# A selective scan: which quarter of a chunk GpSimd's product goes to, and where TensorE turns its rows

## The diff under test

One product that GpSimd made for slot 9 (third quarter) is now made for slot 3 (first quarter), and VectorE makes that of slot 9 in place of that of slot 3. The four products delta*u of the next chunk come after the multiplication by C of slots 5, 6, 7 and 9, no longer 6, 7, 9 and 10. On TensorE the turn of the rows of B stands at the head of slot 11, no longer at its end, and the four turns of delta*u at the head of slots 12 to 15, no longer behind their second addition.

```diff
     LAG = 2
     B_G = [0, 2]
     PE_G = [1, 3]
-    POOL_Q = (9, 11)
+    POOL_Q = (3, 11)
     DVE_Q = [q for q in range(Q) if q // ND in B_G and q not in POOL_Q]
-    DU_AT = {6: 0, 7: 1, 9: 2, 10: 3}
+    DU_AT = {5: 0, 6: 1, 7: 2, 9: 3}
...
                 for T in range(NT + LAG):
                     c, q, g, d = of(T)
                     for n in range(GN):
+                        if T < NT and c + 1 < NC and n == 0:
+                            if q == 11:
+                                turn_rows(c + 1)
+                            elif q >= 12:
+                                turn_du(c + 1, q - 12)
                         if T < NT and kind(T) == "PE":
                             turn_back(T, n)
                         if T >= LAG:
                             add_state(T - LAG, n)
-                        if T < NT and c + 1 < NC:
-                            if q == 11 and n == 3:
-                                turn_rows(c + 1)
-                            elif q >= 12 and n == 1:
-                                turn_du(c + 1, q - 12)
```

## The computation

```python
deltaA = jnp.exp(jnp.einsum('bld,dn->bldn', delta, A))
dBu = jnp.einsum('bld,bln,bld->bldn', delta, Bm, u)

def step(state, inp):
    dA_t, dBu_t, C_t = inp
    state = dA_t * state + dBu_t
    y_t = jnp.einsum('bdn,bn->bd', state, C_t)
    return (state, y_t)
...
y = ys.transpose(1, 0, 2) + u * D_param
y = y * jax.nn.silu(z)
```

## Baseline

| what | value |
|---|---|
| time, median of 3 runs | 3592.21 us (3585.02 to 3593.65) |
| the profiled execution: its time | 3585.74 us |
| its span | 3583.9 us |
| VectorE busy | 2656.9 us (74%) |
| TensorE busy | 3083.9 us (86%) |
| ScalarE busy | 2033.9 us (57%) |
| GpSimd busy | 1013.5 us (28%) |
| scans (L645), 512 of them | 326.2 + 308.6 us, 1278 and 1266 ns each |
| multiplication by C (L529), 128 of them | 580.4 us, 4536 ns each |
| addition into PSUM (L691), 1024 records | 552.5 us, 658 ns each |

### One profiled run, no edit

How to read it: one execution, slowest core, us unless ns; L and a number is a source line. 1 busy time by engine, 2 the same in 40 slices (tenths; PEclk the granted TensorE clock), 3 DMA queues, 4 the chain that set the end, 5 groups by cost and what they waited for, 6 DMA issues and landing times. The chain is left out here.

```text
span 3583.9 us, 46729 instructions
## 1 busy us (share of the span) xinstructions
PE 3083.9 (86%) x14616; PEld 1365.2 (38%) x14617; DVE 2656.9 (74%) x4941; ACT 2033.9 (57%) x4072; POOL 1013.5 (28%) x860
## 2 busy tenths in 40 slices
PE   8958778778778689999999999999999997729993
PEld 3324334334335454223333333333333323616662
DVE  6768898888894548888888888998876763613335
ACT  6866666666661134666777777677777765202221
POOL 0018777788873124110011000110000103230003
PEclk9869899898889899999999999999999999759997
DMA  3352344343423136000010001100000002541113
GB/s 145 121 171 77 111 104 105 81 102 89 114 63 124 61 96 179 19 7 13 16 39 19 7 7 38 29 13 7 20 3 3 4 2 68 187 162 32 32 32 103
DMA packets 176451, 233.42 MB, mean 65 GB/s; under 512 B 34946, under 2 KB 112004, under 8 KB 175860
## 3 DMA queue, kind: packets, MB, share of 16 engines
q1 hardware_dynamic: 169732, 208.97, 20.6%
q0 software_dynamic: 6512, 21.89, 1.7%
HBM read 156.76 MB, written 73.66 MB: 64 GB/s over the span
## 5 line engine op out<-in xcount | busy, mean ns | idle before, releaser
L1555 ACT ACTIVATE xt<-s_p 128x512 f32<-128x512 f32 (+3 forms) x2304 | 1114.9, 582 | 483.1 <-PE s_p L1451 481.5
L1577 DVE TENSOR_REDUCE s_mx<-s_p 128x1 f32<-128x512 f32 x1792 | 1096.7, 680 | 170.0 <-PE s_p L1440 169.7
L1440 PE MATMUL s_p<-s_ks,s_qs 96*128 96x512 bf16 (+3 forms) x2304 | 821.7, 366 | 36.3 <-DVE s_mx L1577 27.9
L1451 PE MATMUL s_p<-s_qs,s_ks 99*128 99x512 bf16 (+3 forms) x2304 | 821.6, 365 | 20.4 <-ACT xt L1555 11.0
L691 PE MATMUL s_p_y<-s_hC,ident 128*128 128x512 f32 x1024 | 552.5, 658 | 146.7 <-POOL s_hC L529 146.6
L529 POOL TENSOR_TENSOR s_hC<-s_h,s_rep_c 128x2048 f32<-128x2048 f32 x128 | 580.4, 4536 | 177.8 <-DVE s_h L645 131.0
L1406 POOL TENSOR_SCALAR_AFFINE_SELECT xt<-xt 128x128 f32<-128x128 f32 x512 | 150.7, 294 | 1445.7 <-ACT xt L1555 1420.7
L1470 PE MATMUL s_p_oT<-xt,s_v 128*17 128x512 f32 (+3 forms) x4608 | 517.0, 565 | 0.0
L1440 PEld LDWEIGHTS s_p<-s_ks,s_qs 96*128 96x128 bf16 x2304 | 223.1, 97 | 525.4 <-DVE s_mx L1577 298.3
L645 DVE TENSOR_TENSOR_SCAN s_h<-s_dA,s_state,s_p_op 128x512 f32<-128x512 f32 x256 | 326.2, 1278 | 85.6 <-ACT s_state L572 49.8
L1451 PEld LDWEIGHTS s_p<-s_qs,s_ks 99*128 99x128 bf16 x2304 | 222.1, 97 | 343.6 <-ACT xt L1555 233.5
(11 more groups left out here) (225 smaller groups left out, 2926.7 us busy)
## 6 DMA issues: line engine op xcount, KB each, us to landing
s_rep_c<-bc SPq DMA_DIRECT2D x32, 1024.0 KB, 8.9
s_rep_b<-bc SPq DMA_DIRECT2D x16, 1024.0 KB, 8.5
qk<-s_ks SPq DMA_DIRECT2D x66, 128.0 KB
sz<-s_sz SPq DMA_DIRECT2D x32, 256.0 KB, 2.3
u<-s_u SPq DMA_DIRECT2D x32, 256.0 KB, 2.4
delta<-s_delta SPq DMA_DIRECT2D x32, 256.0 KB, 2.0
s_delta<-delta SPq DMA_DIRECT2D x32, 256.0 KB, 3.0
s_u<-u SPq DMA_DIRECT2D x32, 256.0 KB, 3.5
```

The source lines that it names most:

```text
L1440: mm = nc.tensor.matmul(p[:, 0:w], qs[0:SR, q_slot(ph), hh * TC + i * P:hh * TC + (i + 1) * P], ks[0:SR, k_slot(G, kc), hh * TC:hh * TC + ...
L1451: nc.tensor.matmul(p_2[k % R2B][:, off:TC], ks[0:SR + 3, k_slot(G, g), hh * TC + x * P:hh * TC + (x + 1) * P], qs[0:SR + 3, q_slot(ph), hh ...
L1555: nc.scalar.activation(pt[j % RPQ][:, hh, off:TC], p_2[k % R2B][:, off:TC], ACT.Exp, scale=DH ** -0.5).then_inc(exp_ready, 1)
L1577: nc.vector.reduce_max(mx[:, ph % 2, hh * 4 + i, kc:kc + 1], p_1[n % R1B][:, 0:w], AXX).then_inc(s1_taken, 1)
```

## Forecast, written ahead of the run

VectorE was taken to bound the scan, so only its idle time could shrink. Shorter last-quarter stall less the second-quarter charge: net 4 to 7 us per chunk, 5.5 likely, about 42 us over eight; 3592 - 42 = 3550 us, range 3533 to 3572.

## Measured

The changed kernel takes 3528.89 us (median of 4 runs, 3528.18 to 3529.29) where the kernel before takes 3589.24 us (4 runs, 3585.02 to 3593.65). The profiled execution took 3528.83 us, its span is 3526.9 us (before 3583.9).

A forecast was written before the change was run, and what follows sets the result against it.

The forecast's parts named there:

- a shorter stall before the last quarter: VectorE's idle time before the first scan of the last quarter should fall from 7.79 to 1 to 3.5 us.
- up to 1 us at the entry to the second quarter: GpSimd's product of 4.55 us in the first quarter costs one small delay, set at up to 1 us.
- the earlier multiplication: Third quarter, GpSimd: the tenth slot's multiplication by C comes some 4 us earlier, counted from the end of the eighth slot.
- the product that VectorE now makes itself: Before the last quarter, VectorE takes 2.28 us more in that stretch; its six products per chunk stay six.
- GpSimd's stretch without a gap: Third quarter: from the sixth slot on GpSimd works without a gap through two products of 4.55 us.
- The turn inside the last quarter: Last quarter: the turn of delta*u moves within the slot, whose length stays: 5.17 us of scans, 0.46 us of wait.
- the earlier turn of the rows of B: Before the last quarter: rows of B are turned before TensorE's wait, so ScalarE does not stand (7.52 us before).
- The rival that was feared: Turns waiting for ScalarE's copy delay transpositions about 1.3 us each, 36 us; long stall stays, near 3610 us; slower: 0.05.
- the middle term: Entry to the second quarter: a cost of up to 1 us, set against the gain at the last quarter.

## Review

### Why the prediction was too high

The forecast was 3550 us (3533 to 3572): a gain of 5.5 us in a chunk, made of a shorter stall before the last quarter, less up to 1 us at the entry to the second quarter. Measured were 3528.9 us, 60 us of gain. All of it comes from moving GpSimd's product: with that line alone changed, the kernel went from 3589.0 to 3524.3 us.

**The main cause, the last quarter: foreseen, and right in size.** GpSimd works in order, and in the third quarter it had no slack: two products of 4.55 us, made for VectorE three slots ahead, stood in its queue before the multiplication by C of slot 9. TensorE's addition of that slot stands in front of the transposition that slot 12, the first of the last quarter, needs. With one of the products gone from there the multiplication started 3.6 us sooner, measured from slot 8 (forecast: some 4 us), and VectorE's stall fell from 7.79 to 1.87 us in the chunk that was read (forecast: 1 to 3.5 us), from 53.5 to 10.8 us in all, 5.3 us in a chunk. Of the 5.9 us in that chunk 3.6 are the earlier multiplication, and 2.3 are the product that VectorE now makes itself, in time in which it had waited; the forecast had both. There is some luck in the size: the chunk read for the forecast had one of the longest stalls (7.79 us; the mean of the eight is 6.7), and the stall that was left came out near the low end (mean 1.35 us). Moving only TensorE's turns left the kernel at 3589.7 us. With the product of the third quarter taken from GpSimd and none given to it in the first, so that VectorE makes seven, the changed kernel took 3554.7 us: 34 us of the gain lie in taking the product out of the third quarter, and 26 us in having GpSimd make one in the first.

**Where it failed: the entry to the second quarter.** The prediction charged the product's new place with up to 1 us there. It gained 1.4 us in a chunk instead: in eight chunks a charge of up to 8 us became a gain of 11.1 us (waits of 17.0 us fell to 5.9). That is most of the 18 us by which the gain passed the forecast. I looked at GpSimd's slack, found the delay small, and counted delay as cost; I did not read what TensorE did meanwhile. TensorE's rows in the kernel before at the entry to the second quarter, and VectorE's second scan there:

```profile
704.36 1.09 PE L678 MATMUL s_p_op<-ident,s_dubT 128*128 128x128 f32 x4 [4.67 <-DVE s_h L645]
705.24 1.92 PE L689 MATMUL s_p_y<-s_u,s_diag 128*128 128x512 f32 x2
706.95 1.92 PE L691 MATMUL s_p_y<-s_hC,ident 128*128 128x512 f32 x2
...
709.57 5.20 DVE L645 TENSOR_TENSOR_SCAN s_h<-s_dA,s_state,s_p_op 128x512 f32<-128x512 f32 x4 [1.24 <-PE s_p_op L678]
```

Windows of the same places, with the granted clock of TensorE (PEclk): TensorE idle in slot 3, the entry to the second quarter, and the stretch behind that entry:

```profile
core 0: us, PE busy (x) PEld busy (x) DVE busy (x) ACT busy (x) POOL busy (x), PEclk, DMA share, GB/s
699.70:704.30 4.60, 0.00 (x0) 0.00 (x0) 4.56 (x4) 3.77 (x7) 3.86 (x1) 0.78 0.15 57
704.36:708.60 4.24, 4.24 (x8) 2.13 (x9) 3.98 (x4) 2.33 (x6) 1.95 (x1) 0.50 0.11 25
709.60:713.50 3.90, 3.90 (x19) 2.31 (x18) 3.82 (x4) 0.74 (x2) 1.58 (x1) 1.00 0.37 131
```

In the changed kernel TensorE's addition stands ahead of that entry:

```profile
765.33 5.24 PE L691 MATMUL s_p_y<-s_hC,ident 128*128 128x512 f32 x8 [4.31 <-POOL s_hC L529]
770.40 0.60 PE L678 MATMUL s_p_op<-ident,s_dubT 128*128 128x128 f32 x4
770.84 1.02 PE L689 MATMUL s_p_y<-s_u,s_diag 128*128 128x512 f32 x2
```

Its windows, of that addition, of the entry and of the stretch behind it:

```profile
765.30:770.40 5.10, 5.07 (x8) 2.21 (x9) 5.10 (x6) 3.50 (x8) 3.45 (x1) 0.69 0.17 65
770.40:772.60 2.20, 2.20 (x10) 1.14 (x9) 2.20 (x3) 2.01 (x5) 1.46 (x2) 1.00 0.00 0
773.00:777.00 4.00, 4.00 (x21) 2.42 (x20) 4.00 (x4) 2.08 (x4) 3.79 (x1) 1.00 0.63 190
```

Before, TensorE did nothing for 4.67 us and then had to give VectorE its transpositions at a granted clock of 0.50, the lower of its two levels, 1.2 GHz of 2.4. The two matmul groups between the first and the second transposition took 1.92 us each; the second scan of slot 4, the first slot of the second quarter, waited 1.24 us for that transposition. In the changed kernel GpSimd's product pushes the multiplication by C of slot 1 back, so that TensorE's addition of it runs from 765.33 until the entry at 770.40. The clock is back at 1.00 when the entry begins, the same groups take 1.02 us, and the second scan does not wait. The Trainium skill describes this in "TensorE: Matmul & The Clock Gate", Part 1: a gate lets half or all of the clock pulses through by how busy the array has been lately. The 0.50 behind the idle stretch and the 1.00 behind the busy one agree with it.

This was tried by itself: the kernel before with four matmuls of zeros in TensorE's idle stretch, and nothing else changed, took 3571.3 us for 3589.2, its waits at that entry falling from 17.0 to 3.9 us; the groups there took 1.02 us at a granted clock of 1.00. And with the product of slot 3 given back to VectorE, GpSimd's delay gone with it, TensorE's idle time of 4.67 us ahead of the entry was there again, the group behind it took 1.92 us at a granted clock of 0.50, and the changed kernel had 17.2 us of these waits and took 3554.7 us. That the clock is the way in which the full change gains there is read from its windows; that a busy TensorE is enough for it, with VectorE's product still in slot 3, is shown.

**Smaller points.** GpSimd's stretch without a gap began with slot 6, the seventh of the chunk, and not with the sixth slot as the prediction has it; nothing hangs on that. VectorE's wait for GpSimd's product of slot 11, 3.3 us in all, went as well, and was not in the sum. The turn inside the last quarter changed nothing, as forecast: 0.48 us of wait per slot for 0.46 in nearly all slots. The prediction let the earlier turn of the rows of B take part in the gain, since ScalarE stood 7.52 us behind it. It did free ScalarE, and that was worth nothing: with only the turns moved, the exponential of slot 12 was ready at 754.83 and the scan began at 762.54, as the transposition on TensorE stood behind the same addition. The rival that was feared, a turn at the head of a slot that waits for ScalarE's copy, did not come about.

Per chunk: 5.3 us at the last quarter, 1.4 at the second, 0.4 at slot 11, together 7.1, where 5.5 had been forecast with the middle term the other way.

### What to carry to other kernels

Where an engine that works ahead for another has its own results on the path, move the favour to a stretch in which it waits: in the third quarter the product made the kernel 34 us slower than when VectorE made it itself, and in the first quarter 26 us faster. When two engines wait behind one late operation, freeing one of them shows nothing; ask which of the two the bottleneck waits for, and move the operation. And when a delay is moved on to TensorE, read the granted clock in the stretch behind it: work that arrives later, just ahead of the place where TensorE is waited for, can be worth more than work that is done early and followed by idle time.

### What the runs showed that was not expected

Added work made a kernel faster. Four matmuls of zeros per chunk (64 records more on TensorE, 14680 for 14616, 3.60 us in a chunk) brought 17.9 us (ratio 0.9955, 0.9942 to 0.9967). Between the two profiled executions the span fell by 14.2 us (3583.9 to 3569.7). VectorE's idle time before its scans fell by 11.7 us (85.6 + 7.7 to 74.0 + 7.6) and the busy time of the scans of the second and fourth quarters by 3.4 us (326.2 to 322.8), together 15.1 us. The stretch of the transpositions behind the matmuls of zeros had a granted clock of 1.00, where it was 0.50 behind the idle stretch.

TensorE's lower clock is still paid at the end of the third quarter in the changed kernel: the addition of slot 9 begins behind 3.94 us of idle time and takes 6.43 us at a mean granted clock of 0.56, where the same eight records of slot 8 take 3.70 us at 1.00. What it would bring to keep TensorE busy there was not tried.
